# Decoder layer: rows 0 to 3 of the attention's result turned and projected among the last scores, weight splits moved

## What was changed

The attention's loop ends two steps earlier, and its tail is written out. In that tail the tiles 0 to 3 are turned and 0 and 1 are projected between the last turned scores and values; from then on tile t's normed result is turned after the product of tile t, two tiles behind. The products go to the banks 0 and 1 of ps in place of 4 and 5, which the queries use later, so that each product waits for the sum of two tiles before, and the first queries for the last sum. The subtraction that makes the low part of wos is done in four parts in steps 26 to 29 of GpSimd's attention loop. The residual's addition for tile t+2 is placed behind the power of tile t. The splits of the query weights 2 and 3 stand in the projection, at tiles 3 and 4, in place of behind it; aT lies elsewhere for this. The loops over tiles are written out.

```diff
 
         woraw = at("woraw", 72, [P, KC, 512], F32)
         wos = at("wos", 174, [P, 2, KC, 512], F32R)
-        aT = at("aT", 80, [P, 2, 2, KC, P], F32R)
+        aT = at("aT", 142, [P, 2, 2, KC, P], F32R)
         attc = at("attc", 190, [P, 2, E], F32)
         x1c = at("x1c", 104, [P, 2, E], F32)
         ro = at("ro", 203, [P, 2, E], F32)
@@ -216,6 +216,7 @@
 
         LAST_ROTATION = range(2, 8)
         LAST_TURNS = (8, 9)
+        WO_TURNS = range(26, 30)
 
         def const_of(par):
 
@@ -462,24 +463,37 @@
                     qk_split(*qk_split_at(i))
                 if 2 <= i < NI // 2 + 2:
                     clear_shift(i - 2)
+                if i in WO_TURNS:
+                    k = i - WO_TURNS[0]
+                    pool.wait_ge(wo_hi, 1)
+                    minus(wos[:, 0, k], wos[:, 1, k], woraw[:, k]).then_inc(wo_lo, 1)
 
             def wq_low(h, j):
                 pool.wait_ge(wq_hi, h + 1)
                 minus(wqs[:, j, 0], wqs[:, j, 1], wqraw[:, j]).then_inc(wq_lo, 1)
 
 
-            pool.wait_ge(wo_hi, 1)
-            minus(wos[:, 0], wos[:, 1], woraw[:]).then_inc(wo_lo, 1)
+            def biased_residual(t):
+                pool.wait_ge(d_xres[t % 2], 16 * (t // 2) + 16)
+                nc.gpsimd.tensor_tensor(xres[:, t % 2], xres[:, t % 2], outbs[:], ALU.add).then_inc(o_res, 1)
+
+            def rstd1(t):
+                s = t % 2
+                pool.wait_ge(o_ve, t + 1)
+                nc.gpsimd.tensor_tensor(small[:, 64 + s:65 + s], small[:, 62 + s:63 + s], mhalf[:, 0:1],
+                                        ALU.pow).then_inc(o_rstd, 1)
+
+            pool.wait_ge(d_bias, 16)
+            biased_residual(0)
+            biased_residual(1)
             wq_low(0, 0)
             wq_low(1, 1)
-            pool.wait_ge(d_bias, 16)
-            with pool.Fori(0, NT // 2) as u:
-                for s in range(2):
-                    pool.wait_ge(d_xres[s], 16 * u + 16)
-                    nc.gpsimd.tensor_tensor(xres[:, s], xres[:, s], outbs[:], ALU.add).then_inc(o_res, 1)
-                    pool.wait_ge(o_ve, 2 * u + s + 1)
-                    nc.gpsimd.tensor_tensor(small[:, 64 + s:65 + s], small[:, 62 + s:63 + s], mhalf[:, 0:1],
-                                            ALU.pow).then_inc(o_rstd, 1)
+            for t in range(NT):
+                rstd1(t)
+                if t + 2 < NT:
+                    biased_residual(t + 2)
+                if t in (3, 4):
+                    wq_low(t - 1, t - 1)
 
 
             def prob_of(j):
@@ -548,8 +562,6 @@
                 minus(vsp[:, 0], vsp[:, 1], VTx[:, g]).then_inc(z_lo, 1)
                 add_mask(h + 3, 3)
 
-            wq_low(2, 2)
-            wq_low(3, 3)
             attend(0, True)
             with pool.Fori(1, XG - 1) as g:
                 finish(g - 1, True)
@@ -632,20 +644,20 @@
                 nc.scalar.activation(pt[:, i % 2, u // 2, u % 2, :, :], heads(ps[:, 4 + u % 2, :], 2), ACT.Exp,
                                      scale=0.25).then_inc(s_exp, 1)
 
-            def a_copies(u, s):
-                act.wait_ge(o_norm, HQ * (u + 1))
-                copy(heads(attc[:, s], HQ), att[:, bass.ds(u * HQ, HQ), s, :]).then_inc(a_copy, 1)
-
-            def a_parts(u, s):
-                t = 2 * u + s
+            def a_copies(t):
+                act.wait_ge(o_norm, HQ * (t // 2 + 1))
+                if t >= 2:
+                    act.wait_ge(a_tr, t - 1)
+                copy(heads(attc[:, t % 2], HQ), att[:, t // 2 * HQ:(t // 2 + 1) * HQ, t % 2, :]).then_inc(a_copy, 1)
+
+            def a_parts(t):
                 act.wait_ge(a_tr, t + 1)
-                copy(aT[:, s, 0], heads(ps[:, 2 + s, :], 4)).then_inc(a_hi, 1)
-
-            def x1_parts(u, s):
-                t = 2 * u + s
+                copy(aT[:, t % 2, 0], heads(ps[:, 2 + t % 2, :], 4)).then_inc(a_hi, 1)
+
+            def x1_parts(t):
                 act.wait_ge(x1_tr, t + 1)
-                copy(x1T[:, 0, :, bass.ds(t * P, P)], heads(ps[:, 6 + s, :], 4)).then_inc(x1_hi, 1)
-                copy(yacc[:, t], x1c[:, s]).then_inc(y_init, 1)
+                copy(x1T[:, 0, :, t * P:(t + 1) * P], heads(ps[:, 6 + t % 2, :], 4)).then_inc(x1_hi, 1)
+                copy(yacc[:, t], x1c[:, t % 2]).then_inc(y_init, 1)
 
 
             act.sem_inc(y_init, 2)
@@ -687,9 +699,8 @@
 
             qk_copy(NT - 2, 0)
             qk_copy(NT - 2, 1)
-            for k in range(1, NI + 2):
-                if k <= NI:
-                    shift_out(k - 1)
+            for k in range(1, NI):
+                shift_out(k - 1)
                 if k >= 2:
                     exps(k - 2, 0)
                     exps(k - 2, 1)
@@ -697,32 +708,37 @@
                     exps(k - 2, 3)
                 if k in LAST_TURNS:
                     qk_copy(NT - 1, k - LAST_TURNS[0])
-                if k >= NI:
-                    if k == NI:
+                if k in (28, 29):
+                    if k == 28:
                         act.wait_ge(d_stk[3], NSTK)
-                    a_copies(0, k - NI)
-            a_parts(0, 0)
-
-
-            act.wait_ge(a_tr, 1)
-            a_copies(1, 0)
-            a_parts(0, 1)
-            with act.Fori(1, NT // 2 - 1) as u:
-                act.wait_ge(a_tr, 2 * u)
-                a_copies(u, 1)
-                a_parts(u, 0)
-                x1_parts(u - 1, 0)
-                act.wait_ge(a_tr, 2 * u + 1)
-                a_copies(u + 1, 0)
-                a_parts(u, 1)
-                x1_parts(u - 1, 1)
-            act.wait_ge(a_tr, NT - 2)
-            a_copies(NT // 2 - 1, 1)
-            for u in range(NT // 2 - 2, NT // 2):
-                for s in range(2):
-                    if u == NT // 2 - 2:
-                        a_parts(u + 1, s)
-                    x1_parts(u, s)
+                    a_copies(k - 28)
+            shift_out(NI - 1)
+            exps(NI - 2, 0)
+            exps(NI - 2, 1)
+            a_parts(0)
+            exps(NI - 2, 2)
+            exps(NI - 2, 3)
+            a_parts(1)
+            a_copies(2)
+            for u in range(4):
+                exps(NI - 1, u)
+            a_copies(3)
+            a_parts(2)
+            a_parts(3)
+            a_copies(4)
+            a_copies(5)
+            a_parts(4)
+            x1_parts(0)
+            a_copies(6)
+            x1_parts(1)
+            a_parts(5)
+            a_copies(7)
+            x1_parts(2)
+            a_parts(6)
+            x1_parts(3)
+            a_parts(7)
+            for t in range(4, NT):
+                x1_parts(t)
 
 
             def q_parts(g, j, nh):
@@ -1081,57 +1097,63 @@
                 high(wqs[:, j, 0], wqraw[:, j]).then_inc(wq_hi, 1)
 
 
-            dve.wait_ge(wo_lo, 1)
-            wq_high(0, 0)
-            wq_high(0, 1)
-
-
             dve.sem_inc(x1_free, 2)
 
-            def a_low(t, s):
+            def a_low(t):
                 dve.wait_ge(a_hi, t + 1)
-                tt(aT[:, s, 1], heads(ps[:, 2 + s, :], 4), aT[:, s, 0].bitcast(F32), ALU.subtract).then_inc(a_lo, 1)
-
-            def x1_low(t, s):
+                tt(aT[:, t % 2, 1], heads(ps[:, 2 + t % 2, :], 4), aT[:, t % 2, 0].bitcast(F32), ALU.subtract
+                   ).then_inc(a_lo, 1)
+
+            def x1_low(t):
                 dve.wait_ge(x1_hi, t + 1)
-                own = bass.ds(t * P, P)
-                tt(x1T[:, 1, :, own], heads(ps[:, 6 + s, :], 4), x1T[:, 0, :, own].bitcast(F32),
+                own = slice(t * P, (t + 1) * P)
+                tt(x1T[:, 1, :, own], heads(ps[:, 6 + t % 2, :], 4), x1T[:, 0, :, own].bitcast(F32),
                    ALU.subtract).then_inc(x1_free, 1)
 
-            def layer1a(t, s):
+            def layer1a(t):
+                s = t % 2
                 dve.wait_ge(o_mm, t + 1)
                 dve.wait_ge(o_res, t + 1)
-                tt(ro[:, s], ps[:, 4 + s, :], xres[:, s], ALU.add).then_inc(o_sum, 1)
+                tt(ro[:, s], ps[:, s, :], xres[:, s], ALU.add).then_inc(o_sum, 1)
                 dve.wait_ge(o_sum, t + 1)
                 stats(ro[:, s], 128 + 6 * s, 140 + 2 * s, o_stat, 2 * t)
                 nc.vector.tensor_scalar(small[:, 62 + s:63 + s], small[:, 141 + 2 * s:142 + 2 * s], EPS, None,
                                         ALU.add).then_inc(o_ve, 1)
 
-            def layer1b(t, s):
+            def layer1b(t):
+                s = t % 2
                 dve.wait_ge(o_rstd, t + 1)
                 dve.wait_ge(y_init, t + 1)
                 nc.vector.tensor_scalar(x1c[:, s], ro[:, s], small[:, 140 + 2 * s:141 + 2 * s],
                                         small[:, 64 + s:65 + s], ALU.subtract, ALU.mult).then_inc(x1_done, 1)
 
+            a_low(0)
             ot_out(NI - 2)
+            a_low(1)
+            dve.wait_ge(wo_lo, KC)
+            wq_high(0, 0)
+            wq_high(0, 1)
+            layer1a(0)
             norm_out(NI - 2)
+            layer1b(0)
+            layer1a(1)
+            a_low(2)
```

(102 more changed lines are left out.)

## The computation

```python
probs = jax.nn.softmax(scores, axis=-1)
ctx = jnp.einsum('bhqk,bkhd->bqhd', probs, v).reshape(b, s, e)
return ctx @ out_w + out_b                               # L0_attn
...
x = _layernorm(x + L0_attn(x), axis=-1)
...
q = (hidden_states @ q_proj_w.T)                         # L0_xattn, first product on the new x
...
```

## Baseline

| | before |
|---|---|
| median of three runs | 801.75 us (801.48 to 803.55) |
| profiled execution, its own time | 797.71 us |
| span of its profile | 795.9 us |
| TensorE matmul busy | 741.9 us (93%) |
| VectorE busy | 504.7 us (63%) |
| ScalarE busy | 400.5 us (50%) |
| GpSimd busy | 358.3 us (45%) |
| mean granted TensorE clock | 0.984 |
| first and last matmul of the output projection start | 267.5 and 299.5 us |

### Profiler output for the unedited kernel

The page is one execution under the profiler, slowest core; times in us unless marked ns, Lnnn a source line. Parts: engine busy times, 40 slices in busy tenths (PEclk is TensorE's granted clock), DMA queues, the critical chain, the costliest instruction groups (busy, mean ns, idle before and its releaser), DMA issues.

```text
span 795.9 us, 13080 instructions
## 1 busy us (share of the span) xinstructions
PE 741.9 (93%) x4520; PEld 534.9 (67%) x4520; DVE 504.7 (63%) x842; ACT 400.5 (50%) x756; POOL 358.3 (45%) x338
## 2 busy tenths in 40 slices
PE   5899999999999798889999999999999999968995
PEld 4778865555555576567777777777777777646863
DVE  4897677777776584346566566655666646567435
ACT  2251127777777443546565554754647646552111
POOL 3531014332001444774755747557565574535402
PEclk9999999999999999999999999999999999979898
DMA  8405990183830023120111201103011002000002
GB/s 323 177 7 110 159 174 2 34 127 58 142 108 1 23 57 107 28 80 14 54 40 26 79 13 47 45 26 76 16 40 40 0 21 85 0 0 1 1 1 106
DMA packets 23151, 48.70 MB, mean 61 GB/s; under 512 B 4622, under 2 KB 5390, under 8 KB 22414
## 3 DMA queue, kind: packets, MB, share of 16 engines
q1 hardware_dynamic: 23114, 48.20, 24.9%
HBM read 33.02 MB, written 2.10 MB: 44 GB/s over the span
## 4 chain that ended last, share of the span: by engine, by line
PE 73%; POOL 8%; issue 8%; DVE 7%; ACT 2%; DMA 1%; POOLq 0%; DVEq 0%; SPq 0%; ACTq 0%
PE ps L1397 29%; PE ps L1669 9%; PE ps L1401 7%; PE ps L1658 6%; PE ps L1544 4%; PE ps L1621 4%; PE ps L1528 3%; PE ps L1498 3%; PE ps L1531 2%; PE ps L1501 2%; PE ps L1615 2%; PE ps L1773 1%; POOL xres L479 1%; POOL small L490 1%; POOL prob L496 1%
## 5 line engine op out<-in xcount | busy, mean ns | idle before, releaser
L1397 PE MATMUL ps<-x1T,wqs 128*128 128x512 f32 x768 | 191.0, 398 | 1.4 <-DVE x1T L1098 1.4
L1397 PEld LDWEIGHTS ps<-x1T,wqs 128*128 128x128 f32 x768 | 141.8, 190 | 29.5 <-DVE x1T L1098 1.6
L1040 DVE TENSOR_REDUCE small<-ps 128x4 f32<-128x1024 f32 x64 | 78.0, 1223 | 14.9 <-PE ps L1501 13.5
L731 ACT ACTIVATE sq<-ps 128x512 f32<-128x512 f32 x64 | 38.1, 596 | 96.1 <-PE ps L1397 95.5
L632 ACT ACTIVATE pt<-ps 128x512 f32<-128x512 f32 x128 | 69.5, 595 | 30.6 <-PE ps L1531 29.9
L1397 PE MATMUL ps<-ws,xs 128*128 128x512 f32 x288 | 67.5, 392 | 1.6 <-POOL ws L384 0.8
L490 POOL TENSOR_TENSOR small<-small,mhalf 128x8 f32<-128x8 f32 x32 | 52.6, 1644 | 25.7 <-DVE small L1140 25.7
L1397 PEld LDWEIGHTS ps<-ws,xs 128*128 128x128 f32 x288 | 53.5, 188 | 13.1 <-POOL ws L384 1.2
L433 POOL COPY vst<-vx 128x128 f32<-128x128 f32 x32 | 9.4, 295 | 108.5 <-PE ps L1544 105.2
L496 POOL TENSOR_TENSOR prob<-prob,maskx 128x512 f32<-128x512 f32 x32 | 41.3, 1290 | 37.4 <-DVE prob L1146 37.4
L1658 PE MATMUL ps<-wxs,vsp 128*128 128x512 f32 x192 | 54.5, 419 | 2.6 <-DVE vwa L1172 1.8
(11 more groups left out here) (179 smaller groups left out, 1438.9 us busy)
## 6 DMA issues: line engine op xcount, KB each, us to landing
stk<-cpt SPq DMA_DIRECT2D x96, 128.0 KB, 6.1
wqraw<-in_wqT SPq DMA_DIRECT2D x32, 256.0 KB, 2.6
wxraw<-in_woT SPq DMA_DIRECT2D x32, 256.0 KB, 2.7
wraw<-in_wqkv SPq DMA_DIRECT2D x3, 1024.0 KB, 11.7
kvraw<-in_wkT SPq DMA_DIRECT2D x2, 1024.0 KB, 7.0
kvraw<-in_wvT SPq DMA_DIRECT2D x2, 1024.0 KB, 10.9
xraw<-in_xT SPq DMA_DIRECT2D x8, 256.0 KB, 6.1
xres<-in_x SPq DMA_DIRECT2D x8, 256.0 KB, 2.7
```

What stands on the lines that cost most here:

```text
L731: nc.scalar.activation(sq[:, j % 2, sl], ps[:, nh, :], ACT.Square)
L1040: nc.vector.tensor_reduce(heads(top_of(i, c), 2), ps[:, 2 * c:2 * c + 2, :].rearrange("p r (j k) -> p r j k", j=2), AX.X, ALU.max).then_in ...
L1397: last = mm(dst, left(a, k), right(b, k), start=at_ == 0, stop=at_ == len(n) - 1)
```

## Expected

TensorE was taken to bound what comes behind the attention's end, so the saving stays: 6.6 us idle less 2.5 still waited and 1.2 of new projection waits is 2.9 us, from 801.75 to 798.9 us, range 796.3 to 802.2.

## Measured

Faster: a run takes 0.92% less time than it did.

The changed kernel took 795.61 us, the median of four executions (793.98 to 796.4), against 802.21 us before. The ratio is 0.9908, with a 95% interval of 0.9883 to 0.9932: 6.6 us less, where 2.9 were forecast. Run once more with more executions it took 793.75 us against 803.23, a ratio of 0.9894 (0.9866 to 0.9921).

The account below looks back on a forecast made before the run.

Parts of the forecast that it names:

- TensorE ran dry at the attention's end: From 250 to 276 us TensorE idles 6.6 us, waiting for other engines; about 2.5 us of waiting would remain.
- the terms of the sum: Attention's end and projection: 6.6 us idle, less 2.5 still waited and 1.2 of added VectorE waits, saves 2.9 us.
- removes no TensorE work: At the attention's end the change only moves two 2.97 us products and four turns into TensorE's holes, removing no work.
- the 1.2 us for more waits in the projection: In the projection VectorE, busy 6.65 us in 8, gets two weight splits more, becoming as long as TensorE: 1.2 us lost.
- the two products among the scores fill the holes: At the attention's end, two products of 2.97 us each, with four turns, go into TensorE's 6.6 us of idle time.
- The danger named: Projection: scaling meets GpSimd's addition in six tiles, losing 5.7 us, giving 804.5 us; chance of slower by over 0.3%: 0.12.

## Review

### Why the prediction was wrong

The direction was right and the size was not: 2.9 us were forecast and 6.6 us came, with 795.61 us just under the low end of 796.3. Times are compared below in two ways. One is the stretch from the last natural scores of the attention to the second half of the first queries, at full clock in every trace: 53.05 us before, 47.90 and 46.68 us in two traces of the changed kernel. The other is the time at equal mean granted clock, an estimate by one common line through the executions of all kernels: 802.0 us before and 795.9 after, 6.2 us apart.

**Main cause.** Before, the turns of the first two tiles stood in TensorE's list between the last scores, at places where their copies were not yet made, so that TensorE stopped there for 2.6 us with scores and values behind the turns; and it waited 2.0 us more for the low parts ahead of the first two products. The second of these low parts stood in VectorE's list behind the norm of the last item, which itself waited until 270.73 us for a turn that TensorE did behind the first product. With the copies, turns and splits of these two tiles moved earlier in the kernel before (and with them, in VectorE's list, the splits of the query weights 0 and 1 moved behind), the stretch fell from 53.05 to 49.60 us, and the kernel took 798.58 us against 803.23, 4.3 us less at equal clock. With the old tail put back in the changed kernel, the stretch was 53.20 us and the time 800.57, 3.9 us over the changed kernel at equal clock. So some 4 of the 6.2 us are the early turns; the place of the two products is worth half a microsecond of that at most (below).

**Right: TensorE ran dry at the attention's end, and the idle time there could be filled.** The prediction counted 6.6 us of idle time up to the second product and left 2.5 us of it. The windows show (7.20 - 4.87) + (8.00 - 5.49) + (8.00 - 6.26) = 6.6 us before and (7.20 - 6.14) + 0 + (8.00 - 7.40) = 1.7 us after, in both traces.

**The step that failed: the terms of the sum.** The prediction had 6.6 - 2.5 - 1.2 = 2.9 us. It put nothing down for the end of the projection, and it took TensorE's busy time as fixed ("removes no TensorE work"). What the windows of the two traces of the changed kernel show in its place, in us saved:

| | forecast | first trace | second trace |
|---|---|---|---|
| idle time filled in the first 23 us | 4.1 | 4.9 | 4.9 |
| idle time in the middle of the projection | -1.2 | -1.15 | 0.05 |
| idle time in its last part | nothing | 0.5 | 0.5 |
| TensorE's busy time for the same work | nothing | 0.9 | 0.9 |
| the stretch | 2.9 | 5.15 | 6.4 |

The middle is from 276 to 300 us before (1.3 us idle), from 278.8 to 294.8 in the first trace (2.45) and from 278.2 to 293.0 in the second (1.25). Turning the normed result of tile t-2 behind the product of tile t, two tiles behind, removed the six waits for x1c that lay there and behind it, 1.8 us in sum; a seventh of 0.95 us was in the 6.6 us already. Waits for the low part of aT came in their place, 2.5 us in the first trace and 1.3 in the second.

The 0.9 us of busy time go with the number of TensorE's stops. In the eight traces of this stretch, with the same 264 or 265 matmuls, busy time was 43.22 us with 16 stops, 42.92 and 42.74 with 13, 42.48 with 9, 42.40 with 8, 42.32 and 42.30 with 7 and 42.02 with 6. A stop is recorded with some 0.1 us of busy time beside its idle time, an estimate from the two ends of this row. Since the ends of matmuls are modelled, that is what the traces record; a sum of idle time alone misses it.

**Luck: the 1.2 us for more waits in the projection.** The first trace has a rise of 1.15 us, but by another cause than the prediction's: VectorE's scaling met GpSimd's addition at tile 4 and took 1.64 us, and the last product waited 1.47 us for its low part, which stands behind that scaling in VectorE's list. In the second trace the scaling took 0.54 us, that wait was 0.37 us, and there was no rise. The two query weight splits do cost something: with them behind the projection the idle time in the middle was 0.96 us, the stretch 46.11 us, and the kernel took 794.5 us, 1.6 us less than the changed one at equal clock (0.6 to 2.5).

**Wrong in the reason: that the two products among the scores fill the holes.** With both products put behind the last values and the early turns kept, the stretch was 47.19 us against 47.90 and 46.68, and the kernel took 795.89 us. What matters is that their operands are ready when the scores are through. An early product mostly moves work ahead: it put the last scores at 11.3 us into the stretch in place of 8.5, and the third product stood no more than 1.0 us earlier.

**The danger named was real, but it was there before too.** The prediction feared that the scaling and the addition would meet in six tiles and expected one or two. They met at two in the first trace of the changed kernel (1.64 us at tile 4, 1.14 at tile 2) and at one in the second (1.03 at tile 2), against 0.54 us without. But in the kernel before they met at three: 1.49 us at tile 0, which the prediction had seen, and 0.89 and 1.50 at tiles 5 and 6, which it hadn't:

```profile
295.57 0.89 DVE L1113 TENSOR_SCALAR x1c<-ro,small 128x512 f32<-128x512 f32 x1
...
298.98 1.50 DVE L1113 TENSOR_SCALAR x1c<-ro,small 128x512 f32<-128x512 f32 x1
```

So the new order made this no worse in these traces (meetings that drew out the addition alone aren't counted). The meeting at tile 4 explains the 1.2 us between the two traces: the waits for the low part of aT were 3.1 us in the one and 1.8 in the other. The Trainium skill, "SBUF — State Buffer", section "Who interferes with whom", says that a tensor_scalar can take the port pair that VectorE and GpSimd share, and that the second to come then waits for the whole instruction of the first. The trace agrees in part: the scaling at tile 2 started 0.45 us behind the addition and ended 0.29 us after it. The one at tile 4 ended at 291.37, behind the addition that ended at 291.09, but by the recorded starts the scaling was the first there, by 0.06 us, so the order isn't borne out.

**What the trace of one execution hid.** The profiled execution of the kernel before took 797.71 us, 4 us less than the median of the timed ones, and had the full clock from 110 to 130 us, where that of the changed kernel fell to 1.2 GHz after a spell with TensorE busy for 4.2 of 6 us. This cost the changed kernel's execution 2.8 us ahead of the stretch. At equal mean clock the kernels still lie 6.2 us apart, so the clock is no cause of the gain. The Trainium skill, "TensorE: Matmul & The Clock Gate", section "What's actually happening", has the clock at half rate after idle time and says that the number of matmuls at that rate varies from run to run. The traces agree: at the same instructions, with 4.22 or 4.23 us busy in the same 6 us, the clock stayed in two of them and fell to half towards its end in three.

**What stays open.** Turning x1c two tiles behind was tried only together with the query weight splits in the projection and the unrolled lists. With the old tail the stretch of the one trace didn't gain (53.20 against 53.05 us: no wait for x1c, but 5.1 us for the low part of aT, with two meetings of scaling and addition in it), while the ten executions lay 2.2 us under the kernel before at equal clock (1.5 to 3.0). With the new tail the step from 49.60 to 46.7 or 47.9 us is theirs together. What each is worth alone wasn't run.

### What to carry to other kernels

In an engine's list, an instruction whose operand isn't ready holds up all the ready ones behind it; look in the chain of waits for short waits (here 1.4 us) in the midst of other work, and move the making of the operand earlier before moving its use. When adding up what a change can win, count the stops as well as the idle time: going from 16 stops to 7 gave 0.9 us here that stood in no idle time, and the last part of a stage belongs in the sum too. Where executions differ by several us in the granted clock, compare a stretch with full clock between two fixed instructions in place of spans, and hold it against the executions at equal clock: one trace with two unlucky meetings of two engines showed no gain (53.20 against 53.05 us) where ten executions lay 2.2 us lower.

### What the runs showed of the hardware that was not expected

- The executions of one kernel on one core spread over 10 us (797.51 to 807.47 in 31 of the kernel before), and the time follows the mean granted clock: 797.5 to 797.7 us at 0.984 to 0.985, 804 to 807.5 at 0.968.
- The granted clock fell in some executions and not in others at the same instructions with the same idle time ahead of them (4.22 or 4.23 of 6 us busy in five traces, of which three fell; six of all eight did), and the fall cost 2.8 us by the start of the last natural scores.
- A VectorE scaling of 0.54 us took 1.64 us beside a GpSimd addition of 1.30 us, and whether they met differed between two traces of the same kernel, which moved a stretch of 48 us by 1.2 us.
- TensorE's recorded busy time for the same 264 or 265 matmuls fell from 43.22 us with 16 stops to 42.02 us with 6.
